# A two-layer decoder with its half-sequence buffers doubled and its banks, accumulators and probability places handed out one by one

## The chip, the cores and the metric

The kernel runs on the 8 cores of one Trainium2 chip. Each core computes one sequence of the batch, with no exchange between cores. The time is the device time of the slowest core in microseconds (us). Engines are TensorE (PE, with PEld for its weight loads), VectorE (DVE), ScalarE (ACT), GpSimd (POOL) and SyncE (SP), which here issues nearly all transfers.

## The reference

The input `x` is 512 tokens by 256 features for each core. Six sublayers follow, each on the normalized input and added to it. All attention has 16 heads of width 16.

```
...
    x = x + _L0_attn_ref(_layernorm(x, axis=-1), ...)         # rotary, causal
    x = x + _L0_xattn_ref(ctx_1024, _layernorm(x, axis=-1), ...)   # keys and values from the context
    x = x + _L0_ffn_ref(_layernorm(x, axis=-1), ...)          # down(silu(gate) * up), width 768
    x = x + _L1_attn_ref(_layernorm(x, axis=-1), ...)         # causal with ALiBi
    x = x + _L1_xattn_ref(_layernorm(x, axis=-1), ctx_1024, ctx_1024, fside_BxSxS2_0, mask_BxSxS2_ik1, ...)
    x = x + _L1_ffn_ref(_layernorm(x, axis=-1), ...)          # ternary weights, 8-bit activations, gelu, width 1024
    return x
```

The second cross attention masks keys, takes the softmax, and then multiplies the probabilities by a given matrix before the product with V:

```
        attn = jax.nn.softmax(attn, axis=-1)
        attn = attn * group_prob[:, None, :, :]
        out = jnp.einsum('bhqk,bhkd->bhqd', attn, v)
```

## The kernel before, in words

The 512 queries are cut into two halves of 256. A sublayer and a half make a unit: units 0 and 1 are the rotary layer, 2 and 3 the first cross attention, 4 and 5 the gated feed-forward, 6 and 7 the ALiBi layer, 8 and 9 the weighted cross attention, 10 and 11 the ternary feed-forward. A unit of attention runs through these steps, whose names stand in the plan:

- front: `stats` and `norm` on VectorE with `rstd` on GpSimd between, `turn_x` on TensorE (a transpose), `take_x` on ScalarE;
- `project` and `take` of q and k, `project_v` and `take_v` (VectorE). q and k are split into three bf16 parts (`cast1`, `part1`, `cast2`, `part2`), and SyncE stacks them by `stack` transfers as rows of `qs` and `ks`, so that one bf16 product of 98 rows gives nearly fp32 logits;
- for each of 4 groups of 4 heads: `search` (TensorE, logits of queries by keys into a bank) and `max` (VectorE, the maximum of each row), in chunks of up to 512 columns, 3, 8 or 8 a group. In groups 1 to 3 of the weighted layer a `total` on ScalarE then takes the exponentials' sum from the same bank. Then `neg` and `turn_neg`, `take_neg`, and `max_rows`, a small transfer that writes the maxima into three more rows of `qs`;
- for each group and each tile of 128 keys (a cell): two `scores` (TensorE, keys by queries, two heads each, into an `e` bank), two `exp` (ScalarE, into a place of `probs`), and `values` (TensorE, the product with V into `acc`, four heads side by side in 32 columns of the array each). In the weighted layer `weigh_v` (VectorE) and `weigh_p` (GpSimd) multiply two heads each by `gT` into `wprobs`;
- `save` (ScalarE, `acc` to `o_sum`), `gather` (TensorE, transposes), `norm_o` (VectorE, the division), and once a unit `turn_o`, `take_o`, `out` (the output projection, L1322) and `add`.

The order on each engine comes from the class `Plan`. It lists each step with its engine, a cost and what it depends on, then places steps one by one: among those that could start on the engine that is free first, within `PATIENCE`, it takes the one with the highest rank, which is the longest path behind it, plus an entry of the table `HURRY` for its stage and unit, less `EAGER` times its start. The engines then run their lists in that order and wait on semaphores. PSUM has 8 banks: two for scores in turn, one `acc`, and five (`RING`) that searches, projections and transposes take as they come free. `probs` has three places in turn, `wprobs` two.

## Time and profile before

| What | us |
|---|---|
| Median of 3 runs (range) | 404.88 (403.12 to 406.35) |
| The profiled execution's own time | 404.67 |
| Span of its slowest core (7), and of the eight | 402.9, 394.7 to 402.9 |
| Busy in the span: TensorE, VectorE, ScalarE, GpSimd | 340.6, 285.7, 226.7, 97.1 |
| Mean granted clock of TensorE, core 7 | 0.936 |

A busy time counts each moment with at least one instruction in flight. The averages mix stages with different limits, and the rows below therefore cut the span at the output projections and at the first maximum of the weighted layer.

### The profile page before, as it was taken

The numbers are of one execution on the slowest core, as the hardware profiler recorded it, in microseconds if no ns is written. First come the engines' busy times: TensorE is split into PE (matmuls) and PEld (weight loads), VectorE is DVE, ScalarE is ACT, GpSimd is POOL, SyncE is SP. The second block draws the span as 40 slices with busy tenths as digits, with TensorE's granted clock in tenths as the row PEclk, the third lists the DMA queues.
The fourth block names the chain that finished last, engine by engine and source line by source line (L and its number), as shares of the span: only waits on it lengthen the run. The fifth ranks groups of instructions, "written<-read, shape, count | busy, mean of one in ns | idle before, by whom it ended". The sixth has DMA issues, their size and how long they took to land.

```text
span 402.9 us, 7206 instructions; the slowest of 8 cores (394.7 to 402.9 us)
## 1 busy us (share of the span) xinstructions
PE 340.6 (85%) x2618; PEld 198.5 (49%) x2618; DVE 285.7 (71%) x638; ACT 226.7 (56%) x494; POOL 97.1 (24%) x94
## 2 busy tenths in 40 slices
PE   1933698599999999989995989999999999996574
PEld 0722454366455444568784655554454434452343
DVE  4584638174599697341532787997999999999585
ACT  1232155355657868743350364476789889983442
POOL 1473031230001000012420120020154557565000
PEclk9985899599999999999999888999999999999859
DMA  7389949595215300224699493005006000000001
GB/s 195 87 105 146 147 61 230 85 113 83 28 20 157 42 4 2 89 69 118 85 116 153 147 119 31 2 10 74 3 2 80 2 1 3 3 2 0 0 0 54
DMA packets 33382, 26.88 MB, mean 67 GB/s; under 512 B 3882, under 2 KB 31786, under 8 KB 33322
## 3 DMA queue, kind: packets, MB, share of 16 engines
q1 hardware_dynamic: 30964, 23.81, 37.0%
q0 software_dynamic: 2384, 2.62, 3.9%
q8 instruction: 21, 0.34, 0.4%
q14 instruction: 13, 0.11, 0.1%
HBM read 14.95 MB, written 0.52 MB: 38 GB/s over the span
## 4 chain that ended last, share of the span: by engine, by line
PE 41%; DVE 24%; DMA 14%; ACT 8%; issue 6%; SPq 4%; POOL 2%; ACTq 0%; DVEq 0%; POOLq 0%
DMA ks<-parts_k 8%; PE e L1265 8%; PE acc L1304 7%; PE bank L1237 6%; PE bank L1205 6%; DVE bank L1008 5%; DVE top L1011 5%; SPq L629 4%; DVE wprobs L782 3%; PE bank L1322 3%; ACT probs L849 3%; DMA qs<-parts_q 3%; PE bank L1335 2%; ACT bank L859 2%; DMA ident<-in_ident 2%
## 5 line engine op out<-in xcount | busy, mean ns | idle before, releaser
L849 ACT ACTIVATE probs<-e 128x512 f32<-128x512 f32 x224 | 118.1, 565 | 37.3 <-PE e L1268 16.3
L1011 DVE TENSOR_REDUCE top<-bank 128x1 f32<-128x512 f32 (+3 forms) x152 | 90.4, 653 | 26.3 <-PE bank L1241 19.7
L1265 PE MATMUL e<-qs,ks 101*128 101x256 bf16 x448 | 82.0, 272 | 8.3 <-DMA qs<-mrows 6.2
L1237 PE MATMUL bank<-ks,qs 98*128 98x512 bf16 (+3 forms) x256 | 72.8, 354 | 19.0 <-DMA qs<-in_slopes 12.7
L1265 PEld LDWEIGHTS e<-qs,ks 101*128 101x128 bf16 x448 | 35.3, 99 | 52.0 <-ACT probs L849 21.3
L782 POOL TENSOR_TENSOR wprobs<-probs,gT 128x512 f32<-128x512 f32 x32 | 44.4, 1398 | 52.3 <-ACT probs L849 28.5
L1304 PE MATMUL acc<-probs,v 128*32 128x256 f32 (+1 forms) x640 | 49.2, 379 | 0.2 <-ACT probs L849 0.2
L1237 PEld LDWEIGHTS bank<-ks,qs 98*128 98x128 bf16 x256 | 24.3, 102 | 48.9 <-issue 26.1
L1008 DVE CUSTOM_DVE_ANT_0 bank<-bank,mneg 128x512 f32<-128x512 f32 x64 | 42.6, 711 | 2.6 <-PE bank L1237 2.5
L732 POOL TENSOR_SCALAR veps<-mv 128x2 f32<-128x2 f32 x12 | 3.0, 253 | 142.7 <-DVE mv L942 142.7
L859 ACT ACTIVATE bank<-bank,top 128x512 f32<-128x512 f32 x48 | 31.8, 669 | 1.2 <-DVE top L1008 1.2
L782 DVE TENSOR_TENSOR wprobs<-probs,gT 128x512 f32<-128x512 f32 x32 | 30.5, 975 | 0.4 <-PE acc L1302 0.2
L1205 PE MATMUL bank<-xnT,weights 128*128 128x256 f32 x96 | 24.7, 409 | 2.8 <-ACT xnT L796 2.5
L1270 PE MATMUL e<-maskT,mats 128*128 128x512 bf16 x64 | 24.3, 380 | 0.0
L1302 PE MATMUL acc<-wprobs,v 128*32 128x256 f32 x256 | 20.3, 388 | 3.8 <-DVE wprobs L782 3.2
L1241 PE MATMUL bank<-mats 128*128 128x128 bf16 (+2 forms) x88 | 23.3, 265 | 0.0
L838 ACT ACTIVATE mrows<-bank 12x256 bf16<-12x256 bf16 x32 | 11.6, 364 | 19.9 <-PE bank L1248 19.7
L1205 PEld LDWEIGHTS bank<-xnT,weights 128*128 128x128 f32 x96 | 18.9, 203 | 7.6 <-issue 2.5
L830 ACT ACTIVATE parts_k<-f_k 128x512 bf16<-128x512 f32 x16 | 10.1, 632 | 20.4 <-DMA ks<-parts_k 16.4
L1304 PEld LDWEIGHTS acc<-probs,v 128*32 128x32 f32 x640 | 13.0, 109 | 17.4 <-issue 16.4
L754 POOL TENSOR_TENSOR f_k<-f_k,parts_k 128x512 f32<-128x512 f32 x8 | 9.7, 1211 | 45.5 <-ACT parts_k L830 45.5
L796 ACT ACTIVATE xnT<-bank 128x512 f32<-128x512 f32 x10 | 5.9, 597 | 24.0 <-PE bank L1188 23.9
(122 smaller groups left out, 512.7 us busy)
## 6 DMA issues: line engine op xcount, KB each, us to landing
qs<-parts_q SPq DMA_DIRECT2D x48, 128.0 KB, 5.0
ks<-parts_k SPq DMA_DIRECT2D x48, 128.0 KB, 6.2
weights<-in_w_attn SPq DMA_DIRECT2D x8, 512.0 KB, 6.1
ffn_area<-in_w SPq DMA_DIRECT2D x2, 1024.0 KB, 7.7
bias_row<-in_b_attn SPq DMA_DIRECT2D x4, 256.0 KB, 8.4
gT<-in_gT SPq DMA_DIRECT2D x1, 1024.0 KB, 5.3
ffn_area<-in_w_down POOLq DMA_DIRECT2D x1, 768.0 KB, 19.0
x<-in_x SPq DMA_DIRECT2D x2, 256.0 KB, 5.0
```

What stands on the lines that cost most here:

```text
L782: ops.tensor_tensor(self.wprobs[:, u % 2, heads, :], self.probs[:, u % PROBS, heads, :], self.gT[:, kt:kt + 1, self.columns(n)].broadcast_ ...
L849: nc.scalar.activation(self.probs[:, u % PROBS, 2 * i:2 * i + 2, q0:], self.e[(2 * u + i) % E_BANKS][:, :, q0:], ACT.Exp, scale=ISCALE).th ...
L859: nc.scalar.activation(bank[:], bank[:], ACT.Exp, bias=least, scale=-1.0, accum_out=self.total[:, half_of(n), g, qt, h:h + 1]).then_inc(do ...
L1008: ins = nc.vector.tensor_tensor_reduce(bank[:], bank[:], self.mneg[:, TH * half_of(n) + qt, :], -ISCALE, HIGHEST, ALU.add, ALU.min, out)
L1011: ins = nc.vector.tensor_reduce(out, bank[:, 0:keys * len(heads)].rearrange("p (h c) -> p h c", c=keys), AX.X, ALU.max)
L1205: ins = mm(bank[:, o * HALF:(o + 1) * HALF], self.weights[:, slot, m, f, o * P:(o + 1) * P], src[:, f, :], start=f == 0, stop=f == F - 1)
L1237: ins = mm(bank[:, k * keys:(k + 1) * keys], self.qs[0:K_SEARCH, half_of(n), h, qt * P:(qt + 1) * P], self.ks[0:K_SEARCH, attention_of(n) ...
L1241: ins = mm(corner, self.diag, self.tri_qk[:, None, :].broadcast_to([P, len(heads), P]), start=False, stop=True, skip_group_check=len(heads ...
L1265: ins = mm(e[:, hh, q0:], self.ks[0:K_ALL, attention_of(n) % 2, h, kt * P:(kt + 1) * P], self.qs[0:K_ALL, half_of(n), h, q0:], start=hh == ...
L1270: ins = mm(e[:], self.diag_mask, self.maskT[:, kt:kt + 1, self.columns(n)].broadcast_to([P, 2, HALF]), start=False, stop=True, skip_group_ ...
L1302: ins = mm(out, vh, self.wprobs[:, u % 2, hh, :], start=first and not summed, stop=last, tile_position=at)
L1304: ins = mm(out, vh, self.probs[:, u % PROBS, hh, q0:], start=first, stop=last, tile_position=at)
```

## The change

Functions that the diff touches stand above. In words:

- **Banks.** `RING = 5`, `E_BANKS = 2` and one `acc` become three banks for searches, projections and transposes, three for scores and two accumulators. All are taken as they come free, by the plan (`place`, `before_in_place`). `probs` grows from three places in turn to six that are taken as they come free. The cells of the two halves may so be interleaved.
- **Buffers for each half.** `mv`, `rstd`, `top`, `mrows`, `o_sum`, `inv`, `o_norm` and `oT` have one copy for each half; waits on the unit before become waits on the unit two before.
- **Weighting in place.** `wprobs` goes. `weigh_v` and `weigh_p` write back into `probs`. In group 0 the sums by `ones_right` become a step `sums` of their own, and the weighting waits for it.
- **Loads.** The three software loads of the gated weights and the two of the masks, on GpSimd, go one by one, each waiting for the one ahead. The first waits for unit 2's last query stack, where before it was unit 1's last key stack. `load_ctx`, `load_qk` and `load_vo` of layer 1 are issued ahead of unit 1's stacks.
- **Memory.** `gT` shares space with the rotary tables, the ternary weights with the gated ones.
- **The plan.** `HURRY` is empty, `EAGER` falls from 5 to 2, `PATIENCE` and several costs change. Entering and leaving products of 32 columns costs 90 and 145 ns in the plan. Some steps get a fixed order (`after`).

```
-E_BANKS = 2
-RING = 5
+BANKS, E_BANKS, ACCS = 3, 3, 2
...
-PROBS = 3
+PROBS = 6
...
-    PATIENCE = {"act": 0, "dve": 250, "pool": 150, "pe": 0, "sp": 250}
-    EAGER = 5.0
+    PATIENCE = {"act": 50, "dve": 0, "pool": 0, "pe": 50, "sp": 150}
+    EAGER = 2.0
...
-    HURRY = {**{("other", n): v for n, v in {0: 1500, 1: 6700, 2: 1800, 3: -10200, 4: 1800, 5: -300, 6: -2300, 8: -19200, 9: 6800, 11: 8300}.items()},
...
+    HURRY = {}
+    TILED, ENTER, LEAVE = ("values", "sums"), 90, 145
...
-        op(("load_gated",), "pool", 4000, [("stack", 1, "k", 2)], late=12000)
-        op(("load_mask",), "pool", 3000, [("out", 0)], late=12000)
+        op(("load_gated", 0), "pool", 1200, [("stack", 2, "q", 2)], work=4500)
+        op(("load_gated", 1), "pool", 1200, [("load_gated", 0)], work=4500)
+        op(("load_gated", 2), "pool", 1200, [("load_gated", 1)], work=6000)
+        op(("load_mask", 0), "pool", 1200, [("load_gated", 2)], work=4500)
+        op(("load_mask", 1), "pool", 1200, [("load_mask", 0)], work=4500)
...
-        self.wprobs = sb("wprobs", [P, 2, HG, HALF], F32)
-        self.o_sum = sb("o_sum", [P, 2, HALF], F32)
...
+        self.o_sum = sb("o_sum", [P, 2, 2, HALF], F32)
...
-        ops.tensor_tensor(self.wprobs[:, u % 2, heads, :], self.probs[:, u % PROBS, heads, :],
-                                      self.gT[:, kt:kt + 1, self.columns(n)].broadcast_to([P, k, HALF]), ALU.mult).then_inc(done, 1)
+        e = self.probs_of(n, g, kt)[:, heads, :]
+        ops.tensor_tensor(e, e, self.gT[:, kt:kt + 1, self.columns(n)].broadcast_to([P, heads.stop - heads.start, HALF]), ALU.mult).then_inc(done, 1)
```

What the plan makes of it shows in the order. TensorE before, around unit 1's output projection (`out`, the line with `oT`); `e` rows are scores, `bank<-ks,qs` searches, `acc` products with V, `mats,top` the maxima's transpose:

```order
L1310 MATMUL bank<-ident,o_sum 128x128 x2
L1237 MATMUL bank<-ks,qs 128x512
L1316 MATMUL bank<-ident,o_norm 128x128 x4
L1265 MATMUL e<-qs,ks 128x256 x4
L1237 MATMUL bank<-ks,qs 128x512 x2
L1322 MATMUL bank<-weights,oT 128x256 x4
L1265 MATMUL e<-qs,ks 128x256 x4
L1304 MATMUL acc<-probs,v 32x256 x4
L1248 MATMUL bank<-mats,top 12x128 x2
L1265 MATMUL e<-qs,ks 128x256 x2
L1237 MATMUL bank<-ks,qs 128x512
L1265 MATMUL e<-qs,ks 128x256 x2
```

TensorE with the change, at the same place:

```order
L1316 MATMUL bank<-ident,o_sum 128x128 x2
L1322 MATMUL bank<-ident,o_norm 128x128 x4
L1328 MATMUL bank<-weights,oT 128x256 x4
L1202 MATMUL bank<-ident,xn 128x128 x4
L1219 MATMUL bank<-xnT,weights 128x256 x4
L1251 MATMUL bank<-ks,qs 128x512 x11
L1262 MATMUL bank<-mats,top 12x128 x2
L1251 MATMUL bank<-ks,qs 128x512 x9
L1262 MATMUL bank<-mats,top 12x128 x2
L1251 MATMUL bank<-ks,qs 128x512 x4
L1275 MATMUL e<-qs,ks 128x256 x4
```

The projection stood among searches and scores of unit 2. Now it is followed by unit 3's transpose and projection, and then by all 24 searches of unit 2's groups 0 to 2, with no scores between.

VectorE before, at the first masked maximum of the weighted layer (`ISA`, with `mneg`; `inv` and `o_norm` are divisions of unit 7, `x` would be a sum):

```order
L1024 TENSOR_TENSOR top<-top 128x2x4
L1026 TENSOR_TENSOR top<-top 128x2x4
L1044 RECIPROCAL inv<-bank 128x8
L1046 TENSOR_TENSOR o_norm<-bank,inv 128x2x64
L1044 RECIPROCAL inv<-bank 128x8
L1046 TENSOR_TENSOR o_norm<-bank,inv 128x2x64
L1008 ISA bank,top<-bank,mneg 128x512
L1008 ISA top 128x1
```

VectorE with the change, at the same place:

```order
L997 TENSOR_TENSOR f_q<-f_q,parts_q 128x512
L997 TENSOR_TENSOR parts_q<-f_q,parts_q 128x512
L1074 TENSOR_TENSOR x<-bank,x 128x512
L957 BN_STATS bn<-x 128x6 x2
L961 BN_AGGR mv<-bn 128x2 x2
L970 TENSOR_SCALAR xn<-x,mv,rstd 128x256 x2
L1028 ISA bank,top<-bank,mneg 128x512
L1028 ISA top 128x1
```

The masked maxima began while unit 7 was in its second group's division. Now unit 7's sum (`x`) and unit 9's statistics and norm stand ahead of the first one.

GpSimd before, between the key parts of unit 1 and of unit 2 (`parts_k` rows), with the three gated loads:

```order
L754 TENSOR_TENSOR f_k<-f_k,parts_k 128x512
L759 TENSOR_TENSOR parts_k<-f_k,parts_k 128x512
L715 DMA wg<-in_w_gate 128x2x768
L716 DMA wu<-in_w_up 128x2x768
L717 DMA ffn_area<-in_w_down 128x6x256
L754 TENSOR_TENSOR f_k<-f_k,parts_k 128x512
L759 TENSOR_TENSOR parts_k<-f_k,parts_k 128x512
```

GpSimd with the change, between the norms of unit 3 and unit 4 (`veps`, `rstd`), with all five software loads (`mixed` holds the gate and up weights):

```order
L758 TENSOR_SCALAR veps<-mv 128x2
L760 TENSOR_TENSOR rstd<-veps,mhalf 128x2
L767 TENSOR_TENSOR x<-x,bias_row 128x512
L751 DMA mixed<-in_w_gate 128x2x768
L751 DMA mixed<-in_w_up 128x2x768
L751 DMA ffn_area<-in_w_down 128x6x256
L751 DMA maskT<-in_maskT 128x4x512
L751 DMA mneg<-in_mask 128x4x512
L792 MEMSET v 128x4x4x16
L758 TENSOR_SCALAR veps<-mv 128x2
L760 TENSOR_TENSOR rstd<-veps,mhalf 128x2
```

The loads moved behind the norms of units 2 and 3, and the two mask loads now follow the gated ones directly, ahead of the norm of unit 4.

## Rows read from the trace of the kernel before

**Rows 1.** Stages of the span: window, busy us (instructions) by engine, granted clock, DMA
```profile
118.00:176.50 58.50, 56.76 (x498) 26.87 (x496) 42.26 (x95) 44.44 (x88) 3.44 (x6) 1.00 0.24 56
279.60:371.30 91.70, 85.39 (x705) 39.98 (x703) 88.37 (x214) 76.99 (x192) 47.86 (x37) 1.00 0.08 11
36.50:118.00 81.50, 71.38 (x555) 42.03 (x556) 48.26 (x110) 38.05 (x85) 13.18 (x14) 0.89 0.68 100
176.50:293.60 117.10, 108.22 (x813) 73.72 (x810) 78.76 (x170) 56.43 (x123) 19.67 (x21) 0.96 0.54 78
371.30:402.90 31.60, 18.16 (x102) 11.22 (x102) 20.80 (x53) 12.84 (x17) 0.92 (x2) 0.78 0.05 17
```

**Rows 2.** TensorE in order of time at unit 1's output projection: start, us, instruction
```profile
116.13 1.91 PE L1322 MATMUL bank<-weights,oT 128*128 128x256 f32 x8
```

**Rows 3.** TensorE in order of time near 70 us, idle time ahead in brackets
```profile
74.07 0.61 PE L1265 MATMUL e<-qs,ks 101*128 101x256 bf16 x2 [5.09 <-DMA qs<-mrows]
```

**Rows 4.** Windows of 2 us behind that wait, columns as in rows 1
```profile
76.00:78.00 2.00, 1.39 (x7) 0.35 (x5) 0.00 (x0) 2.00 (x5) 1.15 (x1) 0.50 0.06 14
```

**Rows 5.** Chain that ended last: start, us, what
```profile
136.77 1.08 PE bank L1237 x5
...
176.52 6.55 PE bank L1335 x60
...
188.18 5.19 PE bank L1342 x24
```

**Rows 6.** TensorE in order of time: searches, sums, products, scores
```profile
295.28 0.82 PE L1237 MATMUL bank<-ks,qs 98*128 98x512 bf16 x3 [0.19 <-DVE x L1061]
296.03 0.66 PE L1301 MATMUL acc<-probs,ones_right 128*32 128x256 f32 x8
296.49 0.64 PE L1302 MATMUL acc<-wprobs,v 128*32 128x256 f32 x8
297.06 0.39 PE L1265 MATMUL e<-qs,ks 101*128 101x256 bf16 x2
```

**Rows 7.** VectorE in order of time: unit 6's sum and norm
```profile
260.48 0.69 DVE L1061 TENSOR_TENSOR x<-bank,x 128x512 f32<-128x512 f32 x1
...
263.36 0.73 DVE L951 TENSOR_SCALAR xn<-x,mv,rstd 128x256 f32<-128x256 f32 x2
```

**Rows 8.** TensorE in order of time: unit 8's transpose and query projection
```profile
264.85 0.66 PE L1188 MATMUL bank<-ident,xn 128*128 128x128 f32 x4
...
266.48 1.99 PE L1205 MATMUL bank<-xnT,weights 128*128 128x256 f32 x8
```

**Rows 9.** TensorE in order of time: first searches of unit 2
```profile
105.03 1.24 PE L1237 MATMUL bank<-ks,qs 98*128 98x512 bf16 x5 [0.27 <-DMA qs<-parts_q]
```

**Rows 10.** Groups of VectorE by shape, 118.0 to 176.5 us
```profile
L1011 DVE TENSOR_REDUCE top<-bank 128x1 f32<-128x512 f32 x47 | 29.2, 681 | 2.8 <-PE bank L1237 2.7
```

**Rows 11.** DMA issues: KB each, us from issue to landing
```profile
ffn_area<-in_w_down POOLq DMA_DIRECT2D x1, 768.0 KB, 19.0
...
wg<-in_w_gate POOLq DMA_DIRECT2D x1, 384.0 KB, 8.3
```

**Rows 12.** VectorE in order of time: sums and rounding of the ternary weights
```profile
235.73 2.27 DVE L1087 TENSOR_REDUCE wsum<-ffn_area 128x1 f32<-128x2048 f32 x1
...
242.35 1.29 DVE L1098 TENSOR_SCALAR ffn_area<-ffn_area,winv 128x2048 f32<-128x2048 f32 x1
```

**Rows 13.** Groups of VectorE by shape, 279.6 to 371.3 us
```profile
L951 DVE TENSOR_SCALAR xn<-x,mv,rstd 128x256 f32<-128x256 f32 x4 | 4.3, 1110 | 0.0
```

**Rows 14.** Costliest groups of the page
```profile
L782 POOL TENSOR_TENSOR wprobs<-probs,gT 128x512 f32<-128x512 f32 x32 | 44.4, 1398 | 52.3 <-ACT probs L849 28.5
...
L1008 DVE CUSTOM_DVE_ANT_0 bank<-bank,mneg 128x512 f32<-128x512 f32 x64 | 42.6, 711 | 2.6 <-PE bank L1237 2.5
...
L859 ACT ACTIVATE bank<-bank,top 128x512 f32<-128x512 f32 x48 | 31.8, 669 | 1.2 <-DVE top L1008 1.2
L782 DVE TENSOR_TENSOR wprobs<-probs,gT 128x512 f32<-128x512 f32 x32 | 30.5, 975 | 0.4 <-PE acc L1302 0.2
```

More of the change, by code:

```diff
@@ L185, in __init__, with op @@
         self.engine, self.cost, self.late, self.deps, self.drain, self.work = {}, {}, {}, {}, {}, {}
+        self.after, self.room = {}, {}
         self.describe()
         self.schedule()
-    def op(self, name, engine, cost, deps=(), late=None, drain=None, work=0):
+    def op(self, name, engine, cost, deps=(), late=None, drain=None, work=0, room="bank", after=None):
         self.engine[name], self.cost[name] = engine, cost
@@ L237, in front @@
         ready = ("load_x", n) if back < 0 else ("add", back)
-        op(("stats", n), "dve", 950, [ready, ("norm", n - 1) if n else None])
+        op(("stats", n), "dve", 950, [ready])
         op(("rstd", n), "pool", 980, [("stats", n)])
@@ L312, in attention @@
                 ready = [("exp", n, g, kt, i) for i in range(2)]
+                summed = is_weighted(n) and not totals_by_act(n, g)
+                if summed:
+                    op(("sums", n, g, kt), "pe", 450, ready, late=250, drain=("save", n, g) if kt == 0 else None, room="acc", after=prev and ("values", *prev))
                 if is_weighted(n):
-                    old_w = CELLS[u - 2]
-                    wait = [("values", *old_w)] if is_weighted(old_w[0]) else []
-                    op(("weigh_v", n, g, kt), "dve", 150 + dve(2 * width), [("exp", n, g, kt, 1), ("load_g",)] + wait)
@@ L324, in attention @@
-            op(("save", n, g), "act", act(256), [("values", n, g, key_tiles(n)[-1])] + ([("gather", *GROUPS[no - 2])] if no >= 2 else []))
-            op(("gather", n, g), "pe", 300, [("save", n, g)], drain=("norm_o", n, g))
-            prev = before(ATT_UNITS, n)
-            op(("norm_o", n, g), "dve", 445, [("gather", n, g)] + ([("total", n, g, i) for i in range(len(chunks))] if totals_by_act(n, g) else []) + ([("turn_o", prev)] if prev is not None else []) + ([("norm_o", *GROUPS[no - 1])] if no else []))
+                    for i, name, eng, cost in ((1, "weigh_v", "dve", 280 + dve(2 * width)), (0, "weigh_p", "pool", 300 + pool(2 * width))):
+                        op((name, n, g, kt), eng, cost, [("exp", n, g, kt, i), ("load_g",)] + ([("sums", n, g, kt)] if summed else []))
@@ new lines, in attention @@
+                    ready = [("weigh_v", n, g, kt), ("weigh_p", n, g, kt)] + ([("vinit",)] if summed else [])
+                op(("values", n, g, kt), "pe", 4 * width / 2.4 + 25, ready + [("take_v", m) for m in key_units(n)], late=250,
+                   drain=("save", n, g) if kt == 0 and not summed else None, room="acc", after=("sums", n, g, kt) if summed else prev and ("values", *prev))
+            held, prev = group_before(n, g, 2), before(ATT_UNITS, n, 2)
+            op(("save", n, g), "act", act(256), [("values", n, g, key_tiles(n)[-1])] + ([("gather", *held)] if held else []))
@@ L328, in attention @@
+            op(("gather", n, g), "pe", 274, [("save", n, g)], drain=("norm_o", n, g))
+            op(("norm_o", n, g), "dve", 445, [("gather", n, g)] + ([("total", n, g, i) for i in range(len(chunks))] if totals_by_act(n, g) else []) + ([("turn_o", prev)] if prev is not None else []))
+        prev = before(ATT_UNITS, n, 2)
         op(("turn_o", n), "pe", 490, [("norm_o", n, g) for g in range(G)], drain=("take_o", n))
@@ L378, in schedule @@
                 users.setdefault(d, []).append(name)
+        behind = {}
+        for name, first in self.after.items():
+            behind.setdefault(first, []).append(name)
         rank = {}
@@ L384, in path @@
                 x = stack[-1]
-                rest = [y for y in users.get(x, []) if y not in rank]
+                rest = [y for y in users.get(x, []) + behind.get(x, []) if y not in rank]
                 if rest:
@@ L418, in schedule @@
                     starts[name] += self.SWITCH
+                if self.engine[name] == "pe" and (name[0] in self.TILED) != tiled:
+                    starts[name] += self.LEAVE if tiled else self.ENTER
+            if not starts:
+                break
             e = self.engine[min(starts, key=starts.get)]
@@ L584, in bank_of, with e_of, acc_of, probs_of @@
     def bank_of(self, *op):
-        return self.banks[self.plan.bank[op]]
+        return self.banks[self.plan.place[op]]
+    def e_of(self, *op):
+        return self.es[self.plan.place[op]]
+    def acc_of(self, n, g):
+        return self.accs[self.plan.place["save", n, g]]
+    def probs_of(self, n, g, kt):
+        return self.probs[:, self.plan.place["exp", n, g, kt, 0]]
     def taker(self, *op):
-        return self.plan.before_in_bank.get(op)
+        return self.plan.before_in_place.get(op)
     @staticmethod
```

408 lines of the change are left out of this document (194 added, 214 removed).

## Prediction

> **What bounds the kernel now.** I read the stages first, cut at the output projections [rows 1]. The span of core 7 is 402.9 us and the profiled execution took 404.67, so 1.8 us lie outside the span, and the median of the runs shown is 404.88: what I add to the span I may add to the median. In the first cross layer (118.0 to 176.5) TensorE is busy 56.8 of 58.5 us. In the weighted layer (279.6 to 371.3) VectorE is busy 88.4 of 91.7, TensorE 85.4 and ScalarE 77.0. In the layer with rotary embedding (36.5 to 118.0) TensorE has 10 us of idle time and the clock is below full. So the engine that sets the end changes from stage to stage, and in the dense ones nothing stands still.
>
> Second, how the stages join. Before, the first 13 searches of the cross layer stand between scores and products of unit 1: the output projection of unit 1 lies at 116.13, in the order with searches and scores on both sides, and with no idle time ahead [rows 2]. So it is at the weighted layer too: its first masked maximum is taken at 279.6, while the output projection of unit 7 ends only at 293.6 (I cut [rows 1] at these times). The joints cost nothing because one unit runs half a layer behind the other. By the order of the changed kernel this is gone, and on that my forecast rests.
>
> **The rotary layer.** Four things get shorter. (1) TensorE waited 5.09 us for the maxima of unit 1 behind key transfers [rows 3], and then ran at 1.2 GHz (granted clock 0.50) until 80 us [rows 4]: 5.1 + half of 7.5 = 9 us. The maxima were queued on SyncE behind five transfers that shared the line with three software loads. These now start after unit 2's queries are stacked. (2) The value projections of units 2 and 3 move from the dense part into the early hole, 2 x 1.9 = 3.8 us. (3) 13 searches leave the stage, 13 x 0.22 = 2.9 us, by the chain's row of five in 1.08 [rows 5]. (4) The products with V come in runs. Three searches from 295.28 end at 295.93, and the first product group starts 0.10 later. It lasts 0.46 with a second group behind it, and the second, with scores behind it, 0.57 [rows 6]. So a run of n cells costs 0.46 n + 0.2 us. In this layer 24 runs become 7, 17 x 0.2 = 3.4 us. Together 19 us. Against it: the loads of layer 1 (1.25 MB) now go ahead of unit 1's stacks, 2 to 4 us; the casts of unit 3's keys, which stand ahead of exponentials on ScalarE, still wait for unit 2's keys to land, about 4 us; the two halves end together, so that the save, gather, divide, transpose and projection of unit 1 have little under them, about 3 us. I take 10 of these, so the stage gives back 9 us (bounds: 3 and 15). Its end moves from 118.0 to 109.
>
> **The first cross layer.** After unit 1's output projection VectorE adds, takes statistics and normalizes (260.48 to 264.09 for unit 6), TensorE transposes and projects (264.85 to 268.47) [rows 7, 8]. That is 8.0 us from the sum to the end of the projection. The searches stand behind it. Unit 2's queries are ready by then: from the start of their projection at 92.5 (among the other units' work, 12.5 us) to the landed rows and the first search at 105.03 [rows 9], and they start 5 us before the output projection ends. So the gap is 8 us, with 2.4 us of work in it (transpose and projection, which before lay among other work). Then 24 searches, all of unit 2, stand ahead of the first scores. With three banks the fourth search waits for a maximum. A maximum takes 29.2 / 47 = 0.62 us [rows 10]. The 21 that must be over, two subtractions at 0.7 and two negations at 0.35, are 13.0 + 1.4 + 0.7 = 15.1 us. TensorE works 24 x 0.22 = 5.3 us in it, so 9.8 idle. The rest is bound by TensorE as before: 56.8 busy, plus 13 searches and 2 scores (3.3), less the transpose and projection in the gap (2.4), less 20 runs of products (31 become 11: 4.0), is 53.7. Sum 8 + 9.8 + 53.7 + 1.7 of idle as before = 73.2 against 58.5: plus 14.7 (bounds: 8, if half of the block is hidden, and 19, if the clock falls in the gap as at 72 us and the projection takes twice its time). The end moves to 182.2.
>
> **The software loads.** Each now waits for the one ahead. The first of three landed after 8.3 us, the third after 19.0, so 6.3 each [rows 11]. Five in a row are 32 to 42 us. They begin near the end of the rotary layer (about 109) and end at 141 to 151. VectorE reaches the first mask step after 51 maxima and the smaller steps, 37 us behind the gap, at 154: free, but with 3 us to spare at the far end. The Trainium skill, page DMA: Bandwidth & Descriptors, section Anatomy of one DMA — SWDGE (gpsimd) path, gives 2.0 us plus the bytes at 436 GB/s, so about 3 us for 384 KB. By that the chain would end at 125 and the rival on it would fall away. The 8.3 us row, taken beside other traffic, speaks for the long one.
>
> **Gated layer and ALiBi layer.** All projections of units 6 to 9 but two now stand before the first search, TensorE 12 x 1.31 + 2 x 5.2 + 10 x 1.81 + 1.5 = 45.7 us, by five groups in 6.55 and one down product in 5.19 [rows 5]. VectorE meanwhile gets the ternary weights' sums (2.27 each) and six rounding steps at 1.25 to 1.29, which stand ahead of unit 6's maxima [rows 12]. The load of those weights waits for the second down product, 32.5 us in. It lands at 41, and the rounding ends at 57. Twelve maxima and a subtraction bring 66, then TensorE has 46 us of work of unit 7 and the merges, with 5 idle: 117.5 against 117.1 now. Plus 0.4 (bounds: minus 6, plus 6). What came off the later stage (12 us of VectorE work, 19 runs) is paid in the earlier one.
>
> **The weighted layer.** The gap of 8 us comes again. Behind it VectorE has, of its 88.4 us, all but unit 7's sum, unit 9's norm and the head of unit 10, which are 4.3 us of normalizing (L951) and, by the durations of [rows 7] and of small steps near 0.2 to 1.1, some 5.4 more: 9.7, an estimate that leaves 78.7 [rows 13]. Its idle time as before is 3.3, and at the end four cells of unit 9 wait for maxima, exponentials and GpSimd's weightings at 1.4 us each [rows 14], 3 to 5 us more. I take 87 from first maximum to last product. Before, from the end of unit 7's output projection (293.6) to 371.3, it was 77.7, since 16 searches lay ahead. 8 + 87 - 77.7 = plus 17.3 (bounds: 10 and 27). Weighting in place takes the same 0.975 us per cell [rows 14], since operands and sizes stay; the extra wait for the sums holds 8 of 32 cells only, and I price it at nothing under the other half's work. It would cost 8 x 0.5 if there were none.
>
> **The tail.** From the last product (371.3) to the end are 31.6 us, with VectorE busy 20.8 of them [rows 1]. The gather, division, transpose and projection up to unit 9's sum stay at about 6. Behind it unit 11's whole head now comes first, about 5.9, and then the four rounding blocks at 3.3 each and 5.5 for the last transpose, product and store, all of them estimates by the spacing in this stage: 30.6. Minus 1 to 1.5.
>
> **Sum.** -9 + 14.7 + 0.4 + 17.3 - 1.5 = +21.9. The span becomes 424.8, the time 426.6, or 427.
>
> **Rivals.** *The joints are hidden (faster).* One mechanism: the search blocks at both joints are filled by work of the other half and only the 8 us gaps stay, while each gain of the rotary layer is kept. Then -19 in the first layer, +4 in the cross layer, -4 by the runs in the third, +8 in the weighted one, -1.5: minus 12.5, or 392. It needs scores of unit 3 or leftovers of unit 1 between unit 2's searches. The order shows none, so 0.10. Half of it would be no change, 0.07. *Three banks lock VectorE to ScalarE.* In 48 of 64 chunks of the weighted layer a bank is held by search, maximum and total: 0.39 + 0.71 + 0.67 [rows 6, 14] and two hand-overs, near 2.0 us. Three banks then give one chunk per 0.67 us only if ScalarE takes each at once, and it has exponentials of 0.6 between them. At 0.25 us for 48 chunks this costs 12: 439. For it speaks ScalarE's 77 us of work in 92, against it that VectorE has weightings to do between; 0.18. It decides once ScalarE lags by more than one chunk. *The load chain is late.* At 10 us a load the first mask lands at about 149 + 10 and VectorE stands 5 us, and GpSimd's next normalization behind it: 432; 0.07. Otherwise the forecast, 0.58.
>
> **Chances and range.** No change means within 1%, which is about what a measurement of this kernel can tell. The bounds of the parts, not all at the same end, give 412 to 438 for the forecast itself. The range 407 to 443 takes in the bank rival and the late chain and leaves out most of the faster case. Faster 0.11, same 0.08, slower 0.81.
>
> **What would show it.** The changed profile should show no idle time of TensorE for maxima near 70 us; two holes on TensorE of about 8 us behind the output projections of units 1 and 7, each followed by a stretch in which it is busy a third and waits for VectorE (L1031 for the first, L1028 for the second); products in runs; the cross layer at some 73 us from output projection to output projection; a weighted stage of about 95 us from unit 7's output to the last product; and a last stage between 29 and 32 us. I am wrong if the holes are filled, if the rotary layer gives back over 15 us, or if VectorE idles over 8 us inside the weighted layer.

## The result, and the profile after

The changed kernel takes 450.33 us (450.1 to 451.33, 4 runs) where the kernel before takes 404.0 on the same chip: the ratio is 1.116, with an interval of 1.111 to 1.121. I had forecast 427, with a range that ended at 443. The direction held, but the size was half of what came. The span of its slowest core, 5, is 448.3 us. In some executions the cores of one die run at a lower clock and the whole takes some per cent longer; every time and ratio in this document is taken from the others.

Stages of the changed kernel, cut as in [rows 1], with the two gaps and the block of searches apart: window, busy us (instructions) of TensorE, its weight loads, VectorE, ScalarE and GpSimd, granted clock, DMA share, GB/s.

```profile
36.50:97.90 61.40, 57.27 (x522) 38.18 (x520) 37.03 (x88) 34.24 (x80) 7.93 (x8) 0.96 0.43 67
97.90:106.30 8.40, 3.90 (x14) 2.98 (x14) 2.43 (x7) 0.60 (x1) 3.14 (x4) 0.80 1.11 215
106.30:122.00 15.70, 11.49 (x30) 2.53 (x29) 15.01 (x28) 2.84 (x6) 1.57 (x2) 0.71 0.72 114
122.00:177.50 55.50, 52.40 (x481) 28.44 (x479) 35.37 (x81) 39.54 (x82) 2.71 (x5) 0.96 0.25 52
177.50:297.30 119.80, 101.17 (x783) 75.39 (x782) 68.87 (x135) 52.90 (x109) 18.77 (x19) 0.89 0.38 72
297.30:306.70 9.40, 4.90 (x14) 3.54 (x14) 2.43 (x7) 0.60 (x1) 2.19 (x3) 0.67 0.47 55
306.70:413.70 107.00, 87.86 (x618) 37.78 (x616) 90.64 (x192) 74.06 (x180) 50.17 (x32) 0.85 0.06 9
```

Three things stand out. The rotary layer ends at 97.9 instead of 118.0. The gaps behind the output projections of units 1 and 7, up to the end of the next unit's projection, are there, 8.4 and 9.4 us wide, and behind the first stands the block of searches from 106.3 to 122.0, 15.7 us. And from the first masked maximum to the last product the weighted layer takes 107.0 us, in which VectorE is busy 90.6 and stands 16.4. That is the surprise. The granted clock of TensorE is 0.85 there, where it was 1.00 in the kernel before [rows 1].

The gap and the first searches on TensorE, in order of time (start, us, instruction, idle time ahead and who ended it):

```profile
101.74 0.63 PE L1202 MATMUL bank<-ident,xn 128*128 128x128 f32 x4 [3.82 <-DVE xn L970]
103.06 3.39 PE L1219 MATMUL bank<-xnT,weights 128*128 128x256 f32 x8 [0.69 <-ACT xnT L821]
...
109.85 0.39 PE L1251 MATMUL bank<-ks,qs 98*128 98x512 bf16 x1 [0.81 <-DVE top L1031]
110.44 0.39 PE L1251 MATMUL bank<-ks,qs 98*128 98x512 bf16 x1 [0.21 <-DVE top L1031]
```

The projection takes 3.39 us, against 1.99 in [rows 8], since the clock had fallen in the gap (0.57 from 102 to 106, where it is 1.00 from 98 to 102). The searches then wait for one maximum each.

The costliest groups of the changed kernel's page that answer to [rows 14]: busy us, mean ns of one, then the idle time ahead and what ended most of it.

```profile
L808 POOL TENSOR_TENSOR probs<-probs,late 128x512 f32<-128x512 f32 x32 | 50.2, 1588 | 58.7 <-ACT probs L873 29.2
...
L1028 DVE CUSTOM_DVE_ANT_0 bank<-bank,mneg 128x512 f32<-128x512 f32 x64 | 43.1, 711 | 15.4 <-PE bank L1251 15.0
L808 DVE TENSOR_TENSOR probs<-probs,late 128x512 f32<-128x512 f32 x32 | 39.8, 1281 | 4.6 <-ACT probs L873 3.4
...
L881 ACT ACTIVATE bank<-bank,top 128x512 f32<-128x512 f32 x48 | 32.3, 676 | 9.1 <-DVE top L1028 8.5
```

Maxima and totals last what they lasted. The weighting does not: VectorE's is 1281 ns where it was 975, GpSimd's 1588 where it was 1398. The spread of both, from the view of the tile `probs` (ns, shortest, median and longest of 32):

```profile
L808 DVE TENSOR_TENSOR probs<-probs,late x32: 677/1437/1762, 327.2 to 410.0; 128x512 f32<-128x512 f32 x32
L808 POOL TENSOR_TENSOR probs<-probs,late x32: 1265/1712/1777, 327.2 to 409.4; 128x512 f32<-128x512 f32 x32
```

and in the kernel before:

```profile
L782 POOL TENSOR_TENSOR wprobs<-probs,gT x32: 1263/1275/1802, 290.6 to 368.0; 128x512 f32<-128x512 f32 x32
L782 DVE TENSOR_TENSOR wprobs<-probs,gT x32: 676/688/1771, 292.3 to 369.9; 128x512 f32<-128x512 f32 x32
```

So there are two kinds: 0.69 us if VectorE weights alone, up to 1.8 if GpSimd does at the same time. Before, half of VectorE's took 0.69. Now most pay, because the new order puts them in runs. VectorE in order of time, and then the chain that ended last at the same place (start, us, what):

```profile
359.50 0.70 DVE L1028 CUSTOM_DVE_ANT_0 bank<-bank,mneg 128x512 f32<-128x512 f32 x1
...
360.12 10.63 DVE L808 TENSOR_TENSOR probs<-probs,late 128x512 f32<-128x512 f32 x7
370.87 0.70 DVE L1028 CUSTOM_DVE_ANT_0 bank<-bank,mneg 128x512 f32<-128x512 f32 x1
```

```profile
360.26 8.22 DVE probs L808 x5
368.48 0.04 issue
368.53 1.77 PE acc L1309 x16
...
373.49 2.02 ACT bank L881 x6
...
376.96 3.40 ACT bank L881 x10
```

Seven weightings in a row take 10.6 us, and the masked maxima, on which the next scores depend, stand behind them. Beside them GpSimd's start at 361.18, 362.86 and 364.54, one every 1.68 us. So where both engines weight without a pause, a cell of four heads takes 1.68 us. The Trainium skill (SBUF — State Buffer, Who interferes with whom) says that a VectorE instruction with two SBUF inputs contends with a GpSimd one that reads SBUF, and that one with at most one SBUF input does not, unless it runs in a 2-port mode, as `tensor_scalar` can. The rows agree: the weightings pay, and the maxima, with one operand in a bank, stay at 711 ns. The normalization, a `tensor_scalar`, took 1.11 us on the mean in the weighted layer of the kernel before [rows 13], and 0.41 there in a variant in which GpSimd weights nothing (E17, below). The Trainium skill also says there that the loser blocks for the whole instruction. By my estimate from the two durations, the second of two that meet would then take up to 0.69 + 1.27 = 1.96 us, and the longest in the rows are 1.77 and 1.80, near that. I had not weighed this rule.

### The profile page after: what moved, and what is told of

The parts are those of the page before. It is cut to its first block, busy times and chain, and to the rows that moved or that the text cites. A ratio compares the mean times of both kernels' runs of the same rounds, so it can differ in the third digit from the quotient of the medians.

```text
span 448.3 us, 7028 instructions; the slowest of 8 cores (439.0 to 448.3 us)
## 1 busy us (share of the span) xinstructions
PE 356.6 (80%) x2618; PEld 214.5 (48%) x2618; DVE 295.7 (66%) x638; ACT 227.5 (51%) x494; POOL 103.2 (23%) x94
## 4 chain that ended last, share of the span: by engine, by line
PE 57%; DVE 24%; ACT 8%; issue 5%; DMA 3%; POOL 1%; SPq 0%; POOLq 0%; ACTq 0%; DVEq 0%
PE e L1275 9%; PE acc L1309 9%; PE bank L1251 9%; PE bank L1219 7%; DVE top L1031 6%; DVE probs L808 5%; PE bank L1342 4%; PE bank L1328 4%; DVE bank L1028 3%; ACT bank L881 2%; PE bank L1351 2%; PE e L1280 2%; PE bank L1235 2%; ACT probs L873 2%; PE bank L1316 1%
## 5 line engine op out<-in xcount | busy, mean ns | idle before, releaser
L873 ACT ACTIVATE probs<-e 128x512 f32<-128x512 f32 (+1 forms) x224 | 112.6, 577 | 40.9 <-PE e L1275 14.0
L1251 PE MATMUL bank<-ks,qs 98*128 98x512 bf16 (+3 forms) x256 | 89.7, 410 | 29.3 <-DVE top L1031 10.8
L1275 PE MATMUL e<-qs,ks 101*128 101x256 bf16 (+1 forms) x448 | 81.8, 280 | 1.8 <-DMA qs<-mrows 1.2
L808 POOL TENSOR_TENSOR probs<-probs,late 128x512 f32<-128x512 f32 x32 | 50.2, 1588 | 58.7 <-ACT probs L873 29.2
L1309 PE MATMUL acc<-probs,v 128*32 128x256 f32 (+1 forms) x896 | 55.1, 372 | 7.0 <-DVE probs L808 5.6
L1275 PEld LDWEIGHTS e<-qs,ks 101*128 101x128 bf16 x448 | 38.7, 103 | 37.5 <-ACT probs L873 13.0
L1028 DVE CUSTOM_DVE_ANT_0 bank<-bank,mneg 128x512 f32<-128x512 f32 x64 | 43.1, 711 | 15.4 <-PE bank L1251 15.0
L808 DVE TENSOR_TENSOR probs<-probs,late 128x512 f32<-128x512 f32 x32 | 39.8, 1281 | 4.6 <-ACT probs L873 3.4
L1309 PEld LDWEIGHTS acc<-probs,v 128*32 128x32 f32 x896 | 25.7, 110 | 27.3 <-issue 9.1
L1219 PE MATMUL bank<-xnT,weights 128*128 128x256 f32 x96 | 29.6, 472 | 3.7 <-ACT xnT L821 3.7
L1057 DVE RECIPROCAL inv<-bank 128x8 f32<-128x8 f32 x26 | 5.2, 202 | 28.5 <-PE bank L1316 28.5
L1202 PE MATMUL bank<-ident,xn 128*128 128x128 f32 x40 | 7.1, 306 | 16.3 <-DVE xn L970 8.7
```

Of the source, the lines that this page charges most:

```text
L808: ops.tensor_tensor(e, e, self.gT[:, kt:kt + 1, self.columns(n)].broadcast_to([P, heads.stop - heads.start, HALF]), ALU.mult).then_inc(don ...
L873: nc.scalar.activation(self.probs_of(n, g, kt)[:, 2 * i:2 * i + 2, q0:], self.e_of("scores", n, g, kt, i)[:, :, q0:], ACT.Exp, scale=ISCAL ...
L1028: ins = nc.vector.tensor_tensor_reduce(bank[:], bank[:], self.mneg[:, TH * half_of(n) + qt, :], -ISCALE, HIGHEST, ALU.add, ALU.min, out)
L1219: ins = mm(bank[:, o * HALF:(o + 1) * HALF], self.weights[:, slot, m, f, o * P:(o + 1) * P], src[:, f, :], start=f == 0, stop=f == F - 1)
L1251: ins = mm(bank[:, k * keys:(k + 1) * keys], self.qs[0:K_SEARCH, half_of(n), h, qt * P:(qt + 1) * P], self.ks[0:K_SEARCH, attention_of(n) ...
L1275: ins = mm(e[:, hh, q0:], self.ks[0:K_ALL, attention_of(n) % 2, h, kt * P:(kt + 1) * P], self.qs[0:K_ALL, half_of(n), h, q0:], start=hh == ...
```

## The experiments

All 18 runs stand here, by the question they answer. E2, E4, E6, E8, E9 and E10 leave work out and are one execution each, so their differences are good to some 2 us. The runs were made on several chips, and a ratio always compares with the kernel before on the same chip. For some kernels the table gives the span and its pieces, cut at the ends of unit 1's and unit 3's output projections and of the last product with V. A last column says how far ahead of the end of unit 7's output projection the first masked maximum starts.

| Kernel | to unit 1's out | to unit 3's | to last product | to the end | span | maximum ahead |
|---|---|---|---|---|---|---|
| before | 118.0 | 58.5 | 194.8 | 31.6 | 402.9 | 14.0 |
| changed | 97.9 | 79.6 | 236.2 | 34.6 | 448.3 | -9.8 |
| E1, before, no table | 114.8 | 71.0 | 211.2 | 37.9 | 434.9 | 12.9 |
| E7, as E1, three banks | 117.5 | 74.9 | 220.7 | 36.9 | 450.0 | 13.4 |
| E12, changed, banks 4, 2, 2 | 101.3 | 83.7 | 220.1 | 38.4 | 443.5 | -5.4 |
| E13, table for units 6 to 9 | 99.1 | 80.8 | 215.6 | 34.4 | 429.9 | 3.5 |
| E5, changed, table | 106.6 | 65.1 | 206.5 | 32.7 | 410.9 | 15.2 |
| E18, second table, VectorE weights all | 103.8 | 64.3 | 195.7 | 33.3 | 397.1 | 27.6 |

**Is it the emptied table?** E1 empties it in the kernel before.

```
-    HURRY = {**{("other", n): v for n, v in {0: 1500, 1: 6700, ...
+    HURRY = {}
```

> The kernel before with HURRY emptied and nothing else changed: five banks, two score banks, one accumulator, weighting into wprobs, its own PATIENCE and EAGER. Theory A (the emptied table is the change's main cost: without it both halves end a sublayer together and each joint lies open): of the 46 us that the change costs, this alone shows 25 to 40, so 430 to 444, with idle time of TensorE of 8 us or more behind the output projections of units 1 and 7. Theory B (the new buffers, the three banks or the weighting in place cost it): within 2% of 404, with the joints covered as before.

It took 437.6 us, ratio 1.085 (1.072 to 1.098): this line alone costs the kernel before 34 us, where the whole change cost 46. But the mechanism that I gave for it is wrong here. The first masked maximum still stands 12.9 us ahead of unit 7's output projection, and no hole of 8 us follows unit 1's. The loss is spread: plus 12.5 in the cross layer, 16 up to the last product, 6 in the tail, and no wait of TensorE in the two stages below is longer than 4.6 us. Stages of E1, columns as above:

```profile
114.80:185.80 71.00, 65.33 (x521) 29.64 (x519) 52.48 (x114) 46.00 (x91) 3.43 (x6) 0.95 0.19 47
185.80:315.70 129.90, 114.19 (x800) 75.77 (x799) 77.01 (x163) 56.23 (x120) 17.63 (x19) 0.87 0.47 70
```

E5 puts a table back into the changed kernel.

```
-    PATIENCE = {"act": 50, "dve": 0, "pool": 0, "pe": 50, "sp": 150}
-    EAGER = 2.0
+    PATIENCE = {"act": 50, "dve": 0, "pool": 150, "pe": 0, "sp": 400}
+    EAGER = 4.706
...
-    HURRY = {}
+    HURRY = {**{("search", n): v for n, v in {0: 919330, 1: -261610, 2: -582610, 3: 231700, ...
...
```

> The changed kernel with a table in HURRY again (96 entries, found for its own buffers), EAGER 14 and PATIENCE of its own in place of the empty one. Banks, accumulators, places, weighting in place and loads stay as in the change. Theory A (34 of the 46 us come from the emptied table): the halves are staggered again, the 8 us gaps at units 1 and 7 close, and the time is 408 to 420. Theory B (the three banks and the weighting in place cost as much again once the gaps are closed): over 425. If the new buffers are worth something in an order made for them: under 404.

(As built, `EAGER` is 4.7 and the table has 89 entries.) It took 413.2 us, ratio 1.024 (1.020 to 1.029). 37 of 46 us are back, with only the three settings of the order changed. Units 6 to 9 alone, E13:

```
-    HURRY = {}
+    HURRY = {**{("search", n): v for n, v in {6: 79400, 7: -21780, 8: -241140, 9: 128260}.items()},
+             **{("weights", n): v for n, v in {6: -18080, 7: -55510, 8: -343660, 9: -430220}.items()},
...
```

> The changed kernel with entries in HURRY for the steps of units 6 to 9 alone (28 of those of the kernel with its table); EAGER and PATIENCE stay. The order of VectorE then has the first masked maxima of unit 8 behind unit 7's third division and ahead of its sum, as the kernel before has them. If the open joint is most of what the weighted layer lost, the stretch from unit 3's output to the last product, 236 us in the changed kernel, gets 12 to 18 us shorter and the time is 432 to 438. If the layer is as long behind a closed joint, since ScalarE, banks and weightings set it, under 5 us: 445 or more.

(It has 30 entries.) 431.4 us, ratio 1.069 (1.066 to 1.072), 19 us less. The first masked maximum now starts ahead of the end of unit 7's output projection, and unit 3's output to the last product is 20.6 us shorter. So in the changed kernel the open joint is real and, with the order around it, half of the 41 us that this stretch had lost. It is not what an empty table does everywhere, as E1 shows.

**Is it the weighting?** E2 takes nearly all of GpSimd's share away in the changed kernel.

```
         e = self.probs_of(n, g, kt)[:, heads, :]
+        if ops is self.nc.gpsimd:
+            e = e[:, :, 0:2]
...
```

> The changed kernel, in which GpSimd weights 2 of the 256 queries of each of its heads and leaves the others unweighted; the order stays. Theory A (both engines slow each other when they weight at once): VectorE's weighting falls from 1.28 us to about 0.69, its busy time in the weighted stage from 92 by some 15 to 19 us, and the time by 8 to 15, to 435 to 442. Theory B (the weighted stage is a chain through ScalarE and the banks): the weighting gets shorter or not, the time moves less than 4 us.

It took 438.6 us, 12 less, with VectorE's weighting at 689 ns and the maxima unchanged:

```profile
L1032 DVE CUSTOM_DVE_ANT_0 bank<-bank,mneg 128x512 f32<-128x512 f32 x64 | 43.2, 713 | 16.4 <-PE bank L1255 15.9
...
L812 DVE TENSOR_TENSOR probs<-probs,late 128x512 f32<-128x512 f32 x32 | 21.6, 689 | 11.6 <-ACT probs L877 9.7
```

This removes GpSimd's latency together with the contention. E8 takes VectorE's share away instead, by the same edit for the other engine.

> The changed kernel, in which VectorE weights 2 of the 256 queries of each of its heads and leaves the others unweighted, while GpSimd weights all of its own. GpSimd's weighting has nothing beside it then and should take 1.27 us in place of 1.59. 40 us of VectorE's work leave the weighted stage. If VectorE's work sets that stage, its gain is well over the 12 us that leaving out GpSimd's part gave, 425 or less. If the chains through exponential, GpSimd's weighting and product set it, the gain is under 10 us: 440 to 448.

444.6 us, only 6 less, though VectorE's weightings fell from 39.8 to 12.8 us. GpSimd's weighting fell to what it takes alone:

```profile
L812 POOL TENSOR_TENSOR probs<-probs,late 128x512 f32<-128x512 f32 x32 | 40.0, 1269 | 60.5 <-ACT probs L877 30.3
```

So VectorE's work is not what sets that layer in the changed kernel. GpSimd's share, with its latency and with what it costs VectorE, is worth more: 12 us. E6 does as E2 in the kernel before, E10 in the one with a table.

> The kernel before, in which GpSimd weights 2 of the 256 queries of each of its heads into wprobs, which is filled once at the start; the order stays. It prices the same part of the work as in the changed kernel, where leaving it out gave 12 us. If the two engines' slowing each other costs the kernel before as much, 390 to 394. If it is the bunched weightings of the changed kernel that pay, VectorE's weighting falls from 0.975 us on the mean to 0.69 and the time by 0 to 5 us, to 400 to 404.

> The changed kernel with its table (413.2), in which GpSimd weights 2 of the 256 queries of each of its heads and leaves the others unweighted. VectorE's weighting is 1.18 us on the mean there, against 0.975 in the kernel before, where leaving out GpSimd's part gave 8 us. Theory A (the banks): 8 us again, 405. Theory B (the weightings, in place or bunched, are the 9 us that stay): 12 to 17 us, 396 to 401.

E6 took 396.2 us, 8 less than before. E10 took 397.8, 15.5 less than E5. The difference of 7.5 is what GpSimd's share costs more in E5 than in the kernel before. If it adds up so, it is most of the 9 us that E5 was behind, but it is a difference of single executions on two chips.

E11 lets VectorE weight all four heads in the changed kernel. Nothing is left out.

```
-for i, name, eng, cost in ((1, "weigh_v", "dve", 280 + dve(2 * width)), (0, "weigh_p", "pool", ...)):
+for i, name, eng, cost in ((1, "weigh_v", "dve", 190 + dve(4 * width)),):
...
-                self.weigh(dve, nc.vector, slice(2, 4), op, done)
+                self.weigh(dve, nc.vector, slice(0, 4), op, done)
```

> The changed kernel, in which VectorE weights all four heads of a cell in one instruction of 1024 columns, and GpSimd none; nothing is left out. An instruction should take 1.33 us (twice 0.69 less the overhead), 43 us in all, against 40 now, since nothing slows it. If the slowing and GpSimd's latency are what costs, most of the 12 us come back at no loss of work: 438 to 446. If VectorE is the bound of the stage, 452 to 458.

438.9 us, ratio 1.090 (1.085 to 1.095): 11 us better than the changed kernel with the same work done. The plan orders anew here, in few places. The whole weighting of a cell takes 1.22 us on VectorE, less than its half did beside GpSimd (1.281) and less than the 1.68 of both together:

```profile
L808 DVE TENSOR_TENSOR probs<-probs,late 128x1024 f32<-128x1024 f32 x32 | 38.0, 1220 | 2.0 <-ACT probs L873 2.0
```

**Is it the banks?** E4 shortens the totals, and with them the time that a bank is held, in the changed kernel, E9 in the one with a table.

```
-                nc.scalar.activation(bank[:], bank[:], ACT.Exp, bias=least, scale=-1.0,
+                nc.scalar.activation(bank[:, 0:2], bank[:, 0:2], ACT.Exp, scale=0.0,
```

> The changed kernel, in which each of the 48 totals on ScalarE takes 2 of the 512 columns (and the exponential of zero), so that the division of groups 1 to 3 of the weighted layer has a constant in place of the sum. Theory A (three banks, each held by search, maximum and total, lock VectorE to ScalarE): 48 x 0.4 = some 20 us leave ScalarE and each bank is free 0.4 us earlier, the stage from unit 8's first maximum to the last product falls from 107 to 95 or less, the time to 432 to 440. Theory B (the stage is set by VectorE and by the latency at its ends): less than 4 us of gain.

> The changed kernel with its table (413.2), in which each of the 48 totals on ScalarE takes 2 of the 512 columns, so that the division of groups 1 to 3 of the weighted layer has a constant in place of the sum. It asks what the 9 us are that the change still costs once the halves are staggered. Theory A (three banks held by search, maximum and total): 5 to 9 us of gain, 404 to 408. Theory B (the two engines' weightings): under 3 us.

447.8 and 409.4 us, a gain of 2.6 and 3.8. In E4 a total takes 0.17 us where it took 0.68, so a bank is held some 0.5 us less. The lock of VectorE to ScalarE's totals that I gave 12 us shows a quarter of that. The number of banks does matter. E7 is E1 with `RING = 3` for 5, and E12 the changed kernel with `BANKS, E_BANKS, ACCS = 4, 2, 2` for `3, 3, 2`.

> The kernel before with HURRY emptied (437.8) and with RING = 3 besides: three banks for searches, projections and transposes instead of five, two for scores and one accumulator as before. Theory A (three banks make up what the changed kernel is slower than that, 12 us): 446 to 454. Theory B (three banks do as well as five, since VectorE or ScalarE sets the rate of searches): within 3 us of 438.

> The changed kernel with four banks for searches, projections and transposes and two for scores, in place of three and three, two accumulators as before; the table stays empty. If the third bank's lack costs searches (14 to 18 us in the kernel before without a table, for two banks fewer), a fourth gives 4 to 8 us back: 442 to 446. If scores need their third bank as much, within 3 us of 450.

E7 took 451.8, 14 us more than E1, by one execution. E12 took 445.1, ratio 1.104 (1.098 to 1.109), 5 us less than the changed kernel. Behind these totals lies a much larger effect in the weighted layer. From unit 7's output projection to the last product E12 takes 97.9 us where the changed kernel takes 116.4: 18.5 less, on every core between 17 and 22. It loses 14 us in the other four pieces. From first masked maximum to last product VectorE stands 8.1 us instead of 16, at a granted clock of 0.95. E7 is 10 us longer in that layer than E1 (91.5 against 81.3), although VectorE's weighting takes less there (0.93 against 1.03 us). The waits of the masked maxima, E12, then E1 and E7:

```profile
L1028 DVE CUSTOM_DVE_ANT_0 bank<-bank,mneg 128x512 f32<-128x512 f32 x64 | 42.7, 713 | 5.2 <-PE bank L1251 5.2
...
L1001 DVE CUSTOM_DVE_ANT_0 bank<-bank,mneg 128x512 f32<-128x512 f32 x64 | 42.3, 718 | 5.1 <-PE bank L1230 5.0
...
L1001 DVE CUSTOM_DVE_ANT_0 bank<-bank,mneg 128x512 f32<-128x512 f32 x64 | 43.1, 710 | 10.6 <-PE bank L1230 10.6
```

These rows count the wait ahead of the first maximum too. Behind the first one it is 8.8 us in the changed kernel and 3.5 in E12, 6.8 in E7 and 0.4 in E1. So three banks do go with late searches in this layer. Each of the two runs also has another order from the plan, and E12 a bank less for scores, so these are prices of banks and order together.

**The loads.** E3 lets only the first software load wait.

```
-                if self.unmet(pool, *first):
+                if op == ("load_gated", 0) and self.unmet(pool, *first):
```

> The changed kernel with the first software load waiting as now for unit 2's last query stack, and the other four issued with it, not each behind the one ahead. If loads one by one are worth something, the stacks of unit 3 and its row of maxima land later and the cross layer gets 3 to 8 us longer: 453 to 458. If they are not, the time stays within 2 us of 450, since the line has room behind unit 2's stacks.

450.4 us, ratio 1.118 (1.107 to 1.129), no change against the one by one. Single loads landed after 6.3 to 7.2 us, those issued at once after 7.5 to 17.7, and nothing waited for either.

**All weighting on VectorE, in an order found for it.** E14 and E15 are the changed kernel with all weighting on VectorE and two tables found for that.

> The changed kernel with every weighting on VectorE (four heads, 1.22 us each, GpSimd none) and a table found for that (89 entries). Nothing is left out. The changed kernel with a table and both engines weighting took 413.2. Leaving GpSimd's part out gave 15.5 there, and VectorE must do it at 0.53 a cell, 17 us at most where VectorE sets the end. If the two engines' slowing is what stays of the change's cost, 400 to 406, level with the kernel before. If VectorE is the bound of the dense stage, 410 to 416.

> As the one before, with another table (87 entries), to see how much hangs on the table: within 3 us of it.

E14 took 400.1 us and E15 401.6. Against the kernel before, E14 has the ratio 0.992 (0.988 to 0.996) and E15 0.996 (0.992 to 1.000), which is level. E18 is E14 again, beside E16, which has the order of E14, but for two places on three engines, with GpSimd weighting heads 0 and 1 once more.

> The kernel of e14 with the weighting shared again: VectorE weights heads 2 and 3 and GpSimd heads 0 and 1, with the order of e14 on all engines but for two places on three of them. If the move of the weighting to VectorE made e14 what it is, this one takes 6 to 14 us more, 406 to 414. If the new table did it, within 3 us of e14, at 398 to 403.

> The kernel of e14 unchanged, beside e16 on the same chip: 398 to 402, ratio to the kernel before 0.988 to 0.996 again.

E18 took 399.6 us, ratio 0.988 (0.985 to 0.991), so 1% ahead of the kernel before. E16 took 406.4, ratio 1.006 (1.004 to 1.009). In one order the move to VectorE is worth 7 us, and the other table another 7 (E5 to E16). The weighting of the two, E16 first:

```profile
L815 DVE TENSOR_TENSOR probs<-probs,late 128x512 f32<-128x512 f32 x32 | 34.6, 1107 | 2.1 <-PE acc L1294 2.1
```

```profile
L815 DVE TENSOR_TENSOR probs<-probs,late 128x1024 f32<-128x1024 f32 x32 | 38.2, 1221 | 0.8 <-ACT probs L880 0.5
```

E17 makes the same move in the kernel before, with its own table.

> The kernel before, in which VectorE weights all four heads of a cell and GpSimd none; its table, made for the other division, stays. VectorE is its bound in that stage (88.4 of 91.7 us busy), with 30.5 us of weighting, which would become 32 x 1.22 = 39.0. If VectorE's work sets it, plus 6 to 9: 410 to 413. If GpSimd's latency and the slowing weigh as much, within 2 us of 404.

410.0 us, ratio 1.015 (1.011 to 1.018): 6 us worse. Half of VectorE's weightings met no GpSimd work there, so it takes over 8 us of work:

```profile
L781 DVE TENSOR_TENSOR wprobs<-probs,gT 128x1024 f32<-128x1024 f32 x32 | 38.6, 1221 | 6.0 <-PE acc L1299 4.8
```

But from first masked maximum to last product it is busy 89.2 of 98.1 us, against 88.4 of 91.7: the normalizations got shorter, other work moved behind the last product, and the 6 us stand as idle time. 4.8 of it are waits for products, which free the two places of `wprobs`. So VectorE's work alone does not explain it.

## Why the prediction was wrong in size

**What failed: the weighted layer.** I had 8 + 87 - 77.7 = plus 17.3 (bounds 10 and 27). It was 9.4 + 107.0 - 77.7 = plus 38.7. That is 21 us more, 1.4 in the gap and 20 in the layer, of 23 missed in all, since the misses of the other terms nearly cancel. The term that was wrong is the 87: VectorE's work of 78.7 and 8.3 us of idle time, with VectorE as the engine that sets the layer. All three failed.

- *The price of a weighting.* The step that broke is the sentence that weighting in place takes the same 0.975 us per cell since operands and sizes stay. 0.975 was a mean of two kinds, 0.69 and up to 1.77, and which kind a cell gets depends on what GpSimd does at that moment, thus on the order that the change sets anew. Mean 1.281 instead is 32 x 0.306 = 9.8 us of VectorE's work. VectorE was busy 90.6, so 2 more remain. 0.9 of them lie in the subtractions of the maxima's parts (`top<-top`, 333 ns on the mean where it was 225).
- *The idle time.* VectorE stood 16.4 us instead of 8.3. Most of it is waiting for searches: the row of L1028 has 15.0 us in all, 6.2 of them the gap, so 8.8 inside the layer, where they were 2.5 at most [rows 14]. The banks bear on it: with a fourth bank, and another order, VectorE stands 8.1 us in E12 and the layer is 18.5 us shorter, and E7 shows the opposite step. The clock may bear on it too. It was 1.00 in this layer and is 0.85 now: 31 of the 107 us ran at 1.2 GHz, and 7.4 us of the idle time lie in them. In E12 the clock is 0.95. No run parts banks, order and clock.
- *The engine that sets the layer.* E8 took 27 us of weighting off VectorE and gained 6. So the 9.8 us of added work cannot be put down as 9.8 us of time. What E2 and E11 show is that GpSimd's share as a whole, latency and contention together, is worth 12 us if it is left out and 11 if VectorE takes it over.

E13 recovers 19 us of the total, E12 5. These gains overlap, and the 21 us cannot be split among them. The in-place write by itself was not tried apart from its order. E16, with the in-place write, the new banks and both engines, is 0.6% behind the kernel before, so in that order all of them together cost little.

**The rotary layer.** I had 19 us of gains and took 10 of losses against them. It ends 20.1 us earlier, near the gains without the losses, and TensorE is not idle near 70 us any more (busy 19.1 of 20.0 us from 60 to 80, at the full clock, against [rows 3, 4]). The losses from loads ahead of the stacks, from casts behind late keys and from the joined halves were guesses without rows. No run prices the single gains and losses, so that the gains match may be luck. The bound of 15 fell short too. The changed kernel was 11 us better here than I said, which hid part of the miss elsewhere.

**The first cross layer.** Plus 21.1 against plus 14.7, outside the bounds of 8 and 19. The gap was 8.4 for 8, and the block of searches 15.7 for 15.1: both right, worked from [rows 7, 8, 10]. The stretch behind was 55.5. Mine was 53.7 + 1.7 less the 5.3 of searches, 50.1. The clock, 1.00 before in this layer and 0.71 to 0.96 in the changed kernel's pieces, stretches TensorE's work, and I had it in the upper bound only, for the projection. At 0.96 it makes some 2 of these 5 us (an estimate, 0.04 x 55.5); the rest stays open.

**Gated and ALiBi layers.** 119.8 for 117.5, within the bounds. **Tail.** 34.6 for 30.6 (the sum took 30.1), at a mean granted clock of 0.73 from 415 us on against 0.78 in [rows 1]. The clock is most of this miss: on cores 0, 4, 6 and 7 of the same execution, at 0.86 to 0.89, the tail took 31.5 to 31.6 us, on cores 1, 2 and 5, at 0.74, 34.5 to 34.6.

**The loads.** The landing of 6.3 to 7.2 us per load met the estimate of 6.3 each, and the chain did not cost anything, so that rival falls. The Trainium skill, page DMA: Bandwidth & Descriptors, section Anatomy of one DMA — SWDGE (gpsimd) path, gives 2.0 us plus the bytes at 436 GB/s, by my estimate about 3 us for 384 KB; the rows have 7.2 and 6.8, and the measurement decides.

**The rivals.** The hidden joints did not happen: both gaps stood open. The three-bank rival was forecast at 439 through ScalarE's totals. E4 and E9 give the totals 3 to 4 us, not 12. But that three banks make the weighted layer longer, as this rival said, is what E7 and E12 point to, by 10 and 18.5 us with the order in them. It did not stand against the open joints but came on top of them. What had no rival of its own was the two engines meeting in SBUF. And the emptied table, which I priced only where the order showed open joints, loses in many small places as well: E1 lost 34 us with its joints covered.

## What to carry to other kernels

A mean from a group of instructions is a price only if its spread is narrow. Look at the shortest, the median and the longest before you move it into another order, above all where VectorE and GpSimd both read SBUF. When a change removes a tuned order together with other edits, price the order apart from the buffers: here it was 37 of 46 us, and in the better of two orders of their own (E16) the new buffers came within 0.6% of the old ones. A total can hide opposite effects: E12 gained 5 us, by 18.5 in one layer less 14 in the others. Work that is shared with a slower engine can be cheaper undivided: the move gave 11 us in the changed kernel and 7 in E18, and cost 6 in the kernel before. Each of the last two orders had been found for the side that won, so what part is the order's stays open.

## What the runs showed of the hardware

A product of two fp32 operands in SBUF takes 0.69 us for 512 columns and 1.22 for 1024 on VectorE. Beside GpSimd's, of 1.27 us alone, VectorE's takes up to 1.77 and GpSimd's up to 1.80. In a run of both without a pause, one of each took 1.68. Masked maxima, which read a bank and one SBUF operand, took 683 to 733 ns in the changed kernel and 691 to 735 in E11, where GpSimd weights nothing. A normalization (`tensor_scalar`, 256 columns, all in SBUF) took 1.11 us on the mean in the weighted layer of the kernel before and 0.41 in E17, where GpSimd weights nothing.
